# Attention scores from six products of bf16 parts in 64 rows, two heads on the two halves of the array's rows

**Profile.** One profiled execution on the slowest core, in us unless ns is written; L12 is line 12 of the kernel. 1 busy time (PEld: TensorE's weight loads), 2 busy tenths in 40 slices (PEclk: granted clock), 3 DMA queues, 4 the chain that ended last, 5 costly groups with the idle time before them and its releaser, 6 DMA issues. The chain is left out here.

```text
span 922.2 us, 17122 instructions
## 1 busy us (share of the span) xinstructions
PE 765.2 (83%) x6047; PEld 400.6 (43%) x6047; DVE 616.7 (67%) x1244; ACT 512.7 (56%) x1048; POOL 322.6 (35%) x437
## 2 busy tenths in 40 slices
PE   6887499999999999979999889988456789898900
PEld 2333244444444344434444334433145568787700
DVE  6898587777768878747878756784034435565556
ACT  3562166777667686656776565778335234343423
POOL 3773012211212321542231462232261516564632
PEclk9996599999999999989999998999889799999955
DMA  6469173033334314444144172101342135332182
GB/s 164 133 164 216 37 159 63 19 54 63 58 61 64 64 52 86 70 94 63 25 80 97 34 131 44 36 19 50 91 138 59 59 75 141 87 87 75 47 205 80
DMA packets 112340, 77.04 MB, mean 84 GB/s; under 512 B 44203, under 2 KB 95820, under 8 KB 112076
## 3 DMA queue, kind: packets, MB, share of 16 engines
q1 hardware_dynamic: 99408, 63.02, 31.9%
q0 software_dynamic: 4352, 8.99, 3.0%
q10 hardware_dynamic: 8498, 3.97, 1.7%
HBM read 46.89 MB, written 26.56 MB: 80 GB/s over the span
## 5 line engine op out<-in xcount | busy, mean ns | idle before, releaser
L1147 ACT ACTIVATE expT<-ps 128x512 f32<-128x512 f32 (+1 forms) x640 | 334.2, 553 | 172.4 <-PE ps L1369 167.9
L307 DVE TENSOR_REDUCE block_max<-ps 128x8 f32<-128x1024 f32 x288 | 346.9, 1222 | 112.7 <-PE ps L292 109.7
L1369 PE MATMUL ps<-q_space,k_space 96*128 96x512 bf16 (+3 forms) x768 | 208.6, 334 | 13.5 <-ACT expT L1147 6.1
L289 PE MATMUL ps<-k_space,q_space 96*128 96x512 bf16 (+3 forms) x768 | 182.4, 342 | 15.6 <-DVE block_max L307 8.0
L1342 PE MATMUL ps<-expT,vr 128*9 128x256 f32 (+1 forms) x2560 | 179.5, 362 | 2.0 <-POOL expT L1108 2.0
L1108 POOL TENSOR_SCALAR_AFFINE_SELECT expT<-expT 128x512 f32<-128x512 f32 x128 | 82.3, 655 | 244.8 <-ACT expT L1147 244.6
L1369 PEld LDWEIGHTS ps<-q_space,k_space 96*128 96x128 bf16 x768 | 58.4, 98 | 146.3 <-ACT expT L1147 88.9
L289 PEld LDWEIGHTS ps<-k_space,q_space 96*128 96x128 bf16 x768 | 71.1, 100 | 79.8 <-DVE block_max L307 20.6
L1551 POOL DMA_INDIRECT expert_rows<-row_ring,tile_to x72 | 68.9, 957 | 69.2 <-ACT row_ring L1635 47.2
L292 PE MATMUL ps<-later,identb 128*128 128x128 bf16 x448 | 79.1, 235 | 0.0
L717 POOL DMA_INDIRECT sorted_rows<-rows,places x64 | 63.3, 989 | 42.2 <-DVE places L902 24.4
(11 more groups left out here) (200 smaller groups left out, 952.3 us busy)
## 6 DMA issues: line engine op xcount, KB each, us to landing
q_space<-q_parts SPq DMA_DIRECT2D x48, 192.0 KB
row_ring<-sorted_rows SPq DMA_DIRECT2D x72, 65.0 KB, 1.9
k_space<-k_parts SPq DMA_DIRECT2D x32, 128.0 KB
q_parts<-parts SPq DMA_DIRECT2D x24, 128.0 KB, 2.4
k_parts<-parts SPq DMA_DIRECT2D x24, 128.0 KB, 3.1
k_space<-k_parts SPq DMA_DIRECT2D x16, 192.0 KB
v_ones<-v_st SPq DMA_DIRECT2D x8, 288.0 KB, 3.5
vr<-v_ones SPq DMA_DIRECT2D x16, 144.0 KB
```

What stands on the lines that cost most here:

```text
L289: nc.tensor.matmul(psw[:, at:at + n], qr[:, g % RING, hh, qi * P:(qi + 1) * P], kr[:, g % RING, hh, lo:lo + n], start=at % CT == 0, stop=F ...
L307: nc.vector.reduce_max(out, src, AX_X).then_inc(wide_used, 1)
L1147: act.activation(expT[:, (NS * g + s) % PTN, hh, 0:width], ps[:, B_S + hh % 2, 0:width], ACT.Exp, scale=SCALE).then_inc(exp_ok, 1)
L1369: last = nc.tensor.matmul(ps[:, B_S + hh % 2, col:col + m], kr[:, g % RING, hh, kt * P:(kt + 1) * P], qr[:, g % RING, hh, q0:q0 + m], star ...
```

**Timings so far.**

| | before |
|---|---|
| median of 3 runs | 921.34 us (919.48 to 923.12) |
| the profiled execution's own time | 923.93 us |
| its span in the profile | 922.2 us |
| TensorE busy | 765.2 us, 83% |
| VectorE busy | 616.7 us, 67% |
| ScalarE busy | 512.7 us, 56% |
| mean granted TensorE clock | 0.928 |

**Reference program.**

```python
q = _gelu(...).reshape(b, s, H, HD).transpose(0, 2, 1, 3)      # b=4, s=1024, H=16, HD=8
k = _gelu(...).reshape(b, s, H, HD).transpose(0, 2, 1, 3)
scores = jnp.einsum('bhqd,bhkd->bhqk', q, k) * scale
causal = jnp.triu(jnp.ones((s, s), dtype=bool), k=1)
scores = jnp.where(causal[None, None], -jnp.inf, scores)
attn = jax.nn.softmax(scores, axis=-1)
out = jnp.einsum('bhqk,bhkd->bhqd', attn, v)
```

**Modification.** Six products of parts remain of the nine (low with low, low with middle and middle with low are left out), so that a head needs 48 rows and the three of the maximum, in 64 rows. Heads of even number lie in rows 0 to 63, heads of odd number in rows 64 to 127. A max item now takes four blocks of 128 keys of both heads of a pair, one head in each of its two banks, its matmuls alternating between the two halves of the rows. There are 9 items for a pair of heads and still 18 for a group of four; the diagonal blocks are gathered in two of the nine, and only those get the mask. The order in which the maxima of blocks are joined changes with it, and so do the loads: 15 DMAs for a group in place of 10.

```diff
-ROWS = 9 * HD
+ROWS = 6 * HD
-KROWS = 96
+KROWS = 64
...
-HEAD_ITEMS = [[7], [6, 0], [5, 1], [4, 2]]
-MAX_ITEMS = [[(hh, qi) for qi in tiles] for hh in range(GH) for tiles in HEAD_ITEMS]
-MAX_ITEMS[8:8] = [[(0, 3), (1, 3)]]
-MAX_ITEMS.append([(2, 3), (3, 3)])
+QUADS = [[(0, 0, 1), (1, 1, 1), (2, 2, 1), (3, 3, 1)], [(7, 7, 1), (6, 6, 1), (5, 5, 1), (4, 4, 1)],
+         [(4, 0, 4)], [(5, 0, 4)], [(6, 0, 4)], [(7, 0, 4)],
+         [(1, 0, 1), (7, 4, 3)], [(2, 0, 2), (6, 4, 2)], [(3, 0, 3), (5, 4, 1)]]
+DIAGONAL = 2
+MAX_ITEMS = [(f, quad) for f in range(GH // 2) for quad in range(len(QUADS))]
...
+        IN_DMAS = 15
+        Q_RUNS = [(0, 0, 3), (3, 0, 1), (4, 0, 2)]
+        K_RUNS = [(0, 0, 2), (2, 0, 3), (5, 0, 1)]
...
+            for e in range(2):
+                for dst, src, runs in ((qr, qd, Q_RUNS), (kr, kd, K_RUNS)):
+                    for row, part, n in runs:
+                        lo = KROWS * e + HD * row
+                        sp.dma_start(dst[lo:lo + HD * n, r],
+                                     src[b, hg * GH + e:(hg + 1) * GH:2, part:part + n].rearrange("h s d t -> (s d) h t")
+                                     ).then_inc(group_in[r], DMA)
...
+        def head_rows(a, g, hh, cols):
+
+            lo = KROWS * (hh % 2)
+            return a[lo:lo + KROWS, g % RING, hh // 2, cols]
...
         def scores_for_max(pe, odd, g, which):
...
-            for hh, qi, at, lo, n in parts:
-                nc.tensor.matmul(psw[:, at:at + n], qr[:, g % RING, hh, qi * P:(qi + 1) * P],
-                                 kr[:, g % RING, hh, lo:lo + n], start=at % CT == 0, stop=False, skip_group_check=True)
-            for at, n in diags:
-                last = nc.tensor.matmul(psw[:, at:at + n * P], identb[:], later[:, 0:n].rearrange("p n k -> p (n k)"),
-                                        start=False, stop=True, skip_group_check=True)
+            for qi, block, n in QUADS[quad]:
+                for e in range(2):
+                    last = nc.tensor.matmul(ps[:, 2 * odd + e, P * at:P * (at + n)],
+                                            head_rows(qr, g, 2 * f + e, slice(qi * P, (qi + 1) * P)),
+                                            head_rows(kr, g, 2 * f + e, slice(block * P, (block + n) * P)),
+                                            start=at == 0, stop=quad >= DIAGONAL and at + n == 4, skip_group_check=True)
+                at += n
+            if quad < DIAGONAL:
+                for e in range(2):
+                    last = nc.tensor.matmul(ps[:, 2 * odd + e], identb[:], later[:].rearrange("p n k -> p (n k)"),
+                                            start=False, stop=True, skip_group_check=True)
             last.then_inc(wide_ready, 1)
...
         def maxima(dve, odd, g, which):
...
-            nc.vector.reduce_max(out, src, AX_X).then_inc(wide_used, 1)
+            f, quad = MAX_ITEMS[which]
+            at = QUAD_AT[quad]
+            nc.vector.reduce_max(bm[:, g % 2, 2 * f:2 * f + 2, at:at + 4],
+                                 ps[:, 2 * odd:2 * odd + 2].rearrange("p h (n k) -> p h n k", k=P), AX_X).then_inc(wide_used, 1)
...
                                 last = nc.tensor.matmul(ps[:, B_S + hh % 2, col:col + m],
-                                                        kr[:, g % RING, hh, kt * P:(kt + 1) * P],
-                                                        qr[:, g % RING, hh, q0:q0 + m], start=True, stop=True)
+                                                        head_rows(kr, g, hh, slice(kt * P, (kt + 1) * P)),
+                                                        head_rows(qr, g, hh, slice(q0, q0 + m)), start=True, stop=True)
```

More of the change, by code:

```diff
@@ L117 @@
 NDIAG = DIAG_UNTIL[-1]
-BLOCK_AT = [31, 22, 13, 0, 8, 16, 24, 32]
-BLOCKS = 45
-HEAD_ITEMS = [[7], [6, 0], [5, 1], [4, 2]]
-MAX_ITEMS = [[(hh, qi) for qi in tiles] for hh in range(GH) for tiles in HEAD_ITEMS]
-MAX_ITEMS[8:8] = [[(0, 3), (1, 3)]]
-MAX_ITEMS.append([(2, 3), (3, 3)])
+TOP_AT, FULL_AT, BLOCKS = 8, 12, 40
+QUADS = [[(0, 0, 1), (1, 1, 1), (2, 2, 1), (3, 3, 1)], [(7, 7, 1), (6, 6, 1), (5, 5, 1), (4, 4, 1)],
+         [(4, 0, 4)], [(5, 0, 4)], [(6, 0, 4)], [(7, 0, 4)],
+         [(1, 0, 1), (7, 4, 3)], [(2, 0, 2), (6, 4, 2)], [(3, 0, 3), (5, 4, 1)]]
+QUAD_AT = [0, TOP_AT, FULL_AT, FULL_AT + 4, FULL_AT + 8, FULL_AT + 12, 28, 32, 36]
+DIAGONAL = 2
+MAX_ITEMS = [(f, quad) for f in range(GH // 2) for quad in range(len(QUADS))]
 NM = len(MAX_ITEMS)
@@ L236, in block_kernel @@
         q_space = sb(top, "q_space", [P, RING, GH, S], BF16)
-        qr = q_space[0:KROWS]
+        qr = q_space[:, :, 0:GH // 2]
         k_space = sb(top, "k_space", [P, RING, GH, S], BF16)
-        kr = k_space[0:KROWS]
+        kr = k_space[:, :, 0:GH // 2]
         vr = sb(top, "vr", [P, RING, QT, GH * VW])
-        later = sb(top, "later", [P, 2, P], BF16)
+        later = sb(top, "later", [P, 4, P], BF16)
         bm = sb(top, "block_max", [P, 2, GH, BLOCKS])
-        mx = sb(top, "mx", [P, 2, GH, QT])
         wide_ready = sem(top, "wide_ready")
         wide_used = sem(top, "wide_used")
-        IN_DMAS = 10
+        IN_DMAS = 15
+        Q_RUNS = [(0, 0, 3), (3, 0, 1), (4, 0, 2)]
+        K_RUNS = [(0, 0, 2), (2, 0, 3), (5, 0, 1)]
         group_in = [sem(top, f"group_in{r}") for r in range(RING)]
@@ L266, in load_group @@
             sp.dma_start(vr[:, r], vd[b][:, :, hg * GH * VW:(hg + 1) * GH * VW]).then_inc(group_in[r], DMA)
-            fill_rows(sp, qr, r, ROWS, MROWS, 0).then_inc(group_in[r], DMA)
+            for e in range(2):
+                fill_rows(sp, qr, r, KROWS * e + ROWS, KROWS * e + MROWS, 0).then_inc(group_in[r], DMA)
         def fill_rows(sp, a, r, lo, hi, value):
-            return sp.dma_start(a[lo:hi, r].rearrange("p h s -> p (h s)").bitcast(F32), const_d[value].partition_broadcast(hi - lo))
@@ L274, in scores_for_max @@
-        def scores_for_max(pe, odd, g, which):
[L276 to L287, removed]
-            for hh, qi, at, lo, n in parts:
-                nc.tensor.matmul(psw[:, at:at + n], qr[:, g % RING, hh, qi * P:(qi + 1) * P],
-                                 kr[:, g % RING, hh, lo:lo + n], start=at % CT == 0, stop=False, skip_group_check=True)
-            for at, n in diags:
-                last = nc.tensor.matmul(psw[:, at:at + n * P], identb[:], later[:, 0:n].rearrange("p n k -> p (n k)"),
-                                        start=False, stop=True, skip_group_check=True)
+            return sp.dma_start(a[lo:hi, r].rearrange("p h s -> p (h s)").bitcast(F32),
+                                const_d[value, 0:GH * S // 4].partition_broadcast(hi - lo))
@@ new lines, in head_rows @@
+        def head_rows(a, g, hh, cols):
+            lo = KROWS * (hh % 2)
+            return a[lo:lo + KROWS, g % RING, hh // 2, cols]
+        def scores_for_max(pe, odd, g, which):
+            f, quad = MAX_ITEMS[which]
+            at = 0
+            for qi, block, n in QUADS[quad]:
[6 more added lines that the diff above has]
+            if quad < DIAGONAL:
+                for e in range(2):
+                    last = nc.tensor.matmul(ps[:, 2 * odd + e], identb[:], later[:].rearrange("p n k -> p (n k)"),
+                                            start=False, stop=True, skip_group_check=True)
@@ L294, in scores_for_max @@
             last.then_inc(wide_ready, 1)
         def maxima(dve, odd, g, which):
[L298 to L306, removed]
@@ L393, in pair @@
                             if p == 0:
-                                sp.wait_ge(rows_in, DMA * 2 * RING)
+                                sp.wait_ge(rows_in, DMA * 4 * RING)
                                 for i in range(2):
@@ L399, in pair @@
                             for r in ((0, 1), (2,))[p]:
-                                fill_rows(sp, kr, r, ROWS, KROWS, 1).then_inc(rows_in, DMA)
-                                fill_rows(sp, qr, r, MROWS, KROWS, 0).then_inc(rows_in, DMA)
+                                for lo in (0, KROWS):
+                                    fill_rows(sp, kr, r, lo + ROWS, lo + KROWS, 1).then_inc(rows_in, DMA)
+                                    fill_rows(sp, qr, r, lo + MROWS, lo + KROWS, 0).then_inc(rows_in, DMA)
                         if exists(2 * j + p - 1, CHUNKS):
@@ L424, in _ @@
                 nc.gpsimd.affine_select(out=later[:], in_=later[:], compare_op=ALU.is_ge, fill=NEG, base=0,
-                                        pattern=[[0, 2], [-1, P]], channel_multiplier=1).then_inc(mask_ok, 1)
+                                        pattern=[[0, 4], [-1, P]], channel_multiplier=1).then_inc(mask_ok, 1)
                 def root(c, p):
@@ L953, in block_kernel @@
             expT = sb(two, "expT", [P, PTN, GH, CT])
-            fours = sb(two, "fours", [P, GH, 5, 4])
-            twos = sb(two, "twos", [P, GH, 5, 2])
+            fours = sb(two, "fours", [P, GH, 4])
             left = sb(two, "left", [P, GH, QT])
@@ L1004, in place_neg @@
```

(24 more changed lines are left out.)

**After the run.** The kernel now needs 4.2% less time.

The changed kernel took 881.65 us (median of 10 runs, 877.78 to 890.42) where the kernel before took 921.4 us (915.96 to 924.33) on the same chip: a ratio of 0.9579, 95% interval 0.9546 to 0.9613, which applied to 921.4 us is 38.8 us less (the medians themselves differ by 39.8 us). The profiled execution was quicker than the median, 875.18 us with a span of 873.4 us, so that differences of the two traces (48.8 us of span) come out larger than differences of medians.

What follows compares the result with a forecast made beforehand. TensorE was taken to bound the attention stage, busy 155.3 and 148.0 of 160 us. Saving 4.2 us a group over about 15 groups gives 63 us; some two thirds kept, 45 us, gives 876 us, range 845 to 908 us.

Steps and rivals of the forecast that it cites:

- That the two halves overlap, argued from the products with v: Max items on TensorE: matmuls on two row halves run side by side; 4096 f32 columns of v products took 0.84 us.
- The sum: A group's max items on TensorE: scores at half cost, mask columns unchanged, so 10.25 us becomes 6.05 us.
- A saving of 4.2 us for each group, two thirds of it kept: Attention, about 15 groups: 63 us in all, some two thirds expected, as TensorE waits more for reduced banks and exponentials.
- The smaller loads and the joins are off the path: Attention stage: the smaller loads and the joins of maxima were put off the path, with no gain counted for them.
- the columns: TensorE's max items, per group: 18432 score columns and 4096 mask columns at 0.455 ns each; only the scores' cost halves.
- Slower if the halves do not overlap, about 945 us: Max items: column time stays, row-size changes add some 0.2 us eight times a group; slower by over 0.5% had 0.07.
- Nearly all of the gain between 100 and 650 us: Whole kernel: of the 45 us expected to come off, nearly all lies between 100 and 650 us.

**Why the prediction was right in its total and wrong in its parts.**

The forecast was 876 us, and 881.65 us was measured. The main cause is in two parts. The larger: matmuls of two heads run side by side on the two halves of the array's rows. From a kernel with six products, the light loads and the rearranged items but no halves (ratio 0.9805) to the changed one (0.9579) it is 20.8 us, the largest single step. In three groups at full clock the changed kernel took 95.4 us, the one without halves 100.6 us, and one with every head in the same 64 rows 103.4 us, so it is the second half and not the smaller number of rows. The second part: loads of 768 in place of 1152 KB of q and k for a group. A kernel without halves, with the nine products and their loads, had 0.9931, so this is 11.6 us; and the changed kernel took 15 us more when the old number of bytes was loaded under it. The rearranged items gave the remaining 6.4 us. The profiled executions put the parts in the same order. A period is the time from one group's first split of its maxima to the next group's; the 15 periods took 513.6 us before, 507.7 with the rearranged items, 497.5 with the light loads as well, and 466.1 with the halves.

**That the two halves overlap, argued from the products with v, which use separate strips of columns: right, and it goes a little further than was counted.** The sum let only the two heads of a max item overlap. In the trace a turned tile overlaps with the item behind it as well: two full turned tiles and an item, 2048 columns of scores, took 0.87 us before (343.62 to 344.49) and 0.59 us after (306.02 to 306.61). With the item's 1024 columns alone at half it would be about 0.65 us, an estimate from the 0.87 us. The masks of such an item took 0.21 us more before; 14 of 18 items no longer have any, but four have wider ones, and their columns in all stayed the same.

**A saving of 4.2 us for each group, two thirds of it kept, because TensorE would wait more for VectorE and ScalarE: right in kind, mis-sized.** The 13 periods without the long wait told below fell by 27.5 us, 2.1 for each, half of the 4.2 us, the rearranged items included (3.2 in two of the first five, which have little or no side work, that is, work of the other stages laid between the slots, 1.2 to 2.2 in the other three of them, and 1.7 to 2.5 in those with side work). More waits came. Weight loads of turned tiles waited for exponentials for 28.0 us in 160 us before and for 43.9 us in 160 us after, and TensorE's matmuls of items waited for VectorE's reductions for 8.0 us in all before and for 24.9 us after. With half of each reduction left out the changed kernel took 853.62 us, 29.6 us less, and the kernel before only 13.8 us less: the change moved part of the limit to VectorE. The Trainium skill, "TensorEngine Tiling (Array Packing)", section "PSUM Bottleneck", says that tiling speeds up TensorE but not the emptying of PSUM; these two runs agree. Where no side work burdens VectorE, the same cut left a period at 28.0 us. There ScalarE is busy for 21.3 us and TensorE for 27.0 us, with 1.0 us of waits for exponentials, so by the profile it is still TensorE itself that holds it. Why its matmuls take that long is open: the ends of matmuls are modelled. The gaps of 0.43 us before turned tiles that follow a product with v are in the row of the weight loads, while the matmuls run on, and the kernel before has them too (0.43 us before 341.21).

**"The smaller loads and the joins are off the path": this is the step that failed, for the loads.** DMA was busy for about a third of the time on average, and between 200 and 520 us TensorE waited for the loads themselves only once, 0.5 us. But the average hides bursts: from 384.0 to 390.8 us the share was 0.94. A store of attention rows was issued behind that burst of a group's loads and landed after 6.7 us. The matmuls that need these rows stand in TensorE's program order, so it idled 5.4 us near 405 us and then worked at half the clock for 5.5 us. Two of the 15 periods took 42.7 and 40.4 us for that, and 31.7 and 31.3 us after, where the store landed in 2.2 us. With nine products' loads replaced by the lighter ones, and no halves, the same two fell from 39.7 and 37.9 to 33.5 us each. That the total came out is therefore in part luck: the loads, put at nothing, gave 11.6 us where the columns fell short. That the joins of the maxima are off the path was not tested by itself; they are part of the 6.4 us of the rearranged items.

**Slower if the halves do not overlap, about 945 us: it did not come.** The kernel in which they cannot overlap, because all heads lie in one half, took 1087 us; that is far more than was priced, and mostly for another reason than the one given. The price was 0.2 us for each of eight changes between 64-row and 128-row matmuls, 1.6 us a group, read from a gap before the turned scores; that gap is in the row of the weight loads, and the matmuls before it run on through it (342.85 to 343.69). Measured in three groups at full clock, 64 rows cost 103.4 us against 100.6 us for the same products on 96 rows, 0.9 us a group for these changes and everything else. Nearly all of the rest is the granted clock: over the 15 periods of that kernel its mean was 0.71.

**Nearly all of the gain between 100 and 650 us: right for the most part.** In the profiled executions 47.5 of 48.8 us came off the 15 periods and 4.3 us off the time before them, while the last group took 4.4 us more, 41.5 for 37.1 us.

**What to carry to other kernels.**

Where a matmul uses few rows, give successive matmuls to different halves of the rows and different PSUM banks: they run side by side, also across independent pieces of work. Then ask who empties the banks, since that engine takes over part of the limit. And bytes can matter at a low average share of DMA: look for small transfers that are issued behind large ones and needed by an engine that works in order. Here a wait of 5.4 us cost about half as much again in clock, 2.7 us by estimate (half of the 5.5 us worked at 0.50).

**What the runs showed that was not expected.**

A busy TensorE does not always get its full clock. With all heads in rows 0 to 63, it was busy for 56.8 of 56.8 us at a granted clock of 0.50, 1.2 GHz, in one period after the other, and had 1.00 in the three periods from 296 to 399 us; the mean over the profiled execution was 0.757 and the runs lay between 1006.91 and 1110.64 us. With the same products on 96 rows (the added rows hold zeros against ones) the 15 periods but the first ran at 1.00. The last group, which has no max items between its turned tiles, ran at 1.00 before (37.1 us), at 0.88 in the changed kernel (41.5 us), and at 0.91 with six products in 96 rows (40.1 us). These three losses are of kernels with six products in their score matmuls in place of nine. But it is not the whole reason for the last group: the kernel before with half of each reduction left out has all nine products, and its last group took 38.7 us at 0.96:

```profile
599.80:638.50 38.70, 35.74 (x334) 12.83 (x337) 16.41 (x43) 32.34 (x68) 11.87 (x17) 0.96 0.17 47
```

So what lowers the clock of a busy TensorE stays open; that the rows at work do was not tested by itself.
